# Moving the transposes of gathered embedding banks in a DLRM tower kernel

**Profiler page.** How to read it: one execution, slowest core, us unless ns; L and a number is a source line. 1 busy time by engine, 2 the same in 40 slices (tenths; PEclk the granted TensorE clock), 3 DMA queues, 4 the chain that set the end, 5 groups by cost and what they waited for, 6 DMA issues and landing times.

```text
span 353.3 us, 9973 instructions
## 1 busy us (share of the span) xinstructions
PE 329.5 (93%) x4250; PEld 318.5 (90%) x4250; DVE 261.5 (74%) x312; ACT 157.1 (44%) x287; POOL 240.6 (68%) x255
## 2 busy tenths in 40 slices
PE   0878789999999999999999999999999999998996
PEld 0877679999999999999999999999999999988984
DVE  4999988984699647994499656995499746991234
ACT  4669752335424363335424353334524353335323
POOL 5777777777777777777777777777777777771000
PEclk9989999999999999999999999999999999999999
DMA  7999525642356325461256325462256424420310
GB/s 208 381 340 328 133 68 164 170 116 56 80 156 187 98 69 142 110 186 50 70 158 196 103 65 143 96 205 53 70 149 165 138 71 123 105 61 18 91 42 2
DMA packets 32987, 45.60 MB, mean 129 GB/s; under 512 B 18887, under 2 KB 21071, under 8 KB 32942
## 3 DMA queue, kind: packets, MB, share of 16 engines
q1 hardware_dynamic: 24088, 27.13, 26.3%
q0 software_dynamic: 7936, 16.27, 16.9%
q10 hardware_dynamic: 918, 1.56, 1.4%
HBM read 38.73 MB, written 6.20 MB: 127 GB/s over the span
## 4 chain that ended last, share of the span: by engine, by line
PE 79%; POOL 11%; issue 4%; DMA 2%; ACT 1%; DVE 1%; ACTq 1%; DVEq 0%; POOLq 0%
PE ps_feat L516 20%; PE ps_feat L517 20%; PE ps_gram L533 14%; PE ps_mix L551 11%; POOL emb L467 11%; PE ps_feat L493 7%; PE ps_mix L585 4%; PE ps_mix L590 1%; DMA emb<-in_tbl,idx 1%; PE ps_mix L600 1%; DMA idx<-in_ids 1%; PE ps_feat L551 1%; ACTq L381 1%; ACT feat L667 0%; ACT h L697 0%
## 5 line engine op out<-in xcount | busy, mean ns | idle before, releaser
L467 POOL DMA_INDIRECT emb<-in_tbl,idx x248 | 239.9, 967 | 77.8 <-issue 74.4
L780 DVE TENSOR_TENSOR hot<-ids_row,ps_rows 128x1024 fp32r<-128x1024 int32 (+1 forms) x172 | 196.8, 1199 | 10.5 <-PE ps_feat L517 6.7
L516 PE MATMUL ps_feat<-hot,held_h 128*128 128x256 f32 x640 | 162.3, 293 | 14.1 <-DVE held_l L758 10.2
L517 PE MATMUL ps_feat<-hot,held_l 128*128 128x256 f32 x640 | 157.8, 285 | 0.0
L516 PEld LDWEIGHTS ps_feat<-hot,held_h 128*128 128x128 f32 x640 | 124.1, 194 | 17.9 <-issue 15.0
L517 PEld LDWEIGHTS ps_feat<-hot,held_l 128*128 128x128 f32 x640 | 124.4, 194 | 0.0
L667 ACT COPY feat<-ps_feat 128x512 f32<-128x512 f32 (+2 forms) x108 | 65.2, 615 | 115.1 <-PE ps_feat L517 60.6
L533 PEld LDWEIGHTS ps_gram<-feat 128*56 128x56 f32 x2048 | 54.8, 132 | 3.7 <-ACT feat L667 1.5
L533 PE MATMUL ps_gram<-feat 128*56 128x56 f32 x2048 | 57.0, 216 | 1.1 <-ACT feat L667 1.1
L493 PE MATMUL ps_feat<-ident,emb 128*128 128x128 f32 x248 | 38.0, 277 | 4.4 <-DMA emb<-in_tbl,idx 4.3
L680 ACT COPY gram<-ps_gram 120x432 f32<-120x432 f32 x64 | 33.3, 520 | 19.6 <-PE ps_gram L533 18.7
(11 more groups left out here) (113 smaller groups left out, 291.4 us busy)
## 6 DMA issues: line engine op xcount, KB each, us to landing
ids_row<-in_ids_h SPq DMA_DIRECT2D x40, 256.0 KB, 4.4
products_dram<-gram SPq DMA_DIRECT2D x30, 189.0 KB
held_raw<-in_held SPq DMA_DIRECT2D x8, 512.0 KB, 10.9
emb<-in_tbl,idx POOLq DMA_INDIRECT x248, 2.6
z_raw<-products_dram SPq DMA_DIRECT2D x84, 26.0 KB
held_raw<-in_held ACTq DMA_DIRECT2D x2, 512.0 KB, 4.8
dense<-in_dense_t SPq DMA_DIRECT2D x8, 128.0 KB
w1z_raw<-in_W_top SPq DMA_DIRECT2D x3, 234.0 KB
```

The costliest lines, as they stand in the source:

```text
L467: pool.indirect_dma_start(emb[:, h, f, :], None, table, bass.IndirectOffsetOnAxis(ap=idx[:, i * UNIT + h, f:f + 1].bitcast(u32), axis=0),) ...
L516: nc.tensor.matmul(dst, high[:, first + c, :], moving, start=q == 0 and c == 0, stop=False)
L517: ins = nc.tensor.matmul(dst, low[:, first + c, :], moving, start=False, stop=ends)
L780: nc.vector.tensor_tensor(hot[:, n % HOTS, 0:count, :], bass.AP(ids_row, o * UC, [[SLOTS * UC, HR], [0, count], [1, UC]]), row_nums[:, num ...
```

**Old kernel.**

- time, median of 3: 355.77 us (354.15 to 355.91)
- profiled execution, its own time: 355.19 us
- its span: 353.3 us, granted TensorE clock 0.995
- TensorE busy: 329.5 us (93%)
- TensorE busy from 74.4 to 315.0 us: 240.53 of 240.60 us
- VectorE, ScalarE, GpSimd busy: 261.5, 157.1, 240.6 us
- TensorE waiting for VectorE's `held_l`: 10.2 us, once
- TensorE waiting for gathered rows: 4.3 us in 3 places (at 20.79, 48.02 and 59.83 us: 2.42, 1.53, 0.35)
- last gather issued: 318.22 us
- last transposes begin: 323.93 us

**Task.**

```python
e = stack([tbl_f[ids[:, f]] for f in range(26)], axis=1)      # 2048 x 26 x 128
combined = concatenate([e, r_dense_x[:, None, :]], axis=1)    # 2048 x 27 x 128
z = einsum('bfd,bgd->bfg', combined, combined)[:, triu_i, triu_j]   # 351 pairs
h = concatenate([z, r_dense_x], axis=1)                       # 2048 x 479
h = maximum(h @ W_top1 + b_top1, 0)                           # 512
h = maximum(h @ W_top2 + b_top2, 0)                           # 256
y = h @ W_top3                                                # 2048 x 1
```

**Modification.** In every unit the four banks of half 0 are transposed in two places, banks 0 and 1 behind table 3 and banks 2 and 3 behind table 5, in place of one bank behind each of tables 0, 2, 4 and 6. In the six units that are neither first nor last, banks 4, 5 and 6 stand together directly ahead of the first product group; before, one stood behind the last table but one, one between parts of the first layer and one ahead of the products. With it, VectorE's second list for the next unit (`following[1:2]`) stands behind all of `l1`.

```diff
         after = {o: [] for o in tables}
-        for w in range(NB):
-            after[2 * w] += [rows[w]]
-        after[5] += [("dense", 0)]
+        after[3] += rows[0:2]
+        after[5] += rows[2:4] + [("dense", 0)]
         after[6] += z[:1]
         after[7] += z[1:]
...
         if whole:
-            after[end - 1] += rows[NB:NB + 1] + l1[:1] + following[:1]
-            after[end] += l1[1:2] + following[1:2] + rows[NB + 1:NB + 2] + l1[2:] + rows[NB + 2:NB + 3]
+            after[end - 1] += l1[:1] + following[:1]
+            after[end] += l1[1:] + following[1:2] + rows[NB:NB + 3]
         else:
             after[end] += following[:2] + rows[NB:NB + 2 if last else NB + 3]
```

**After the run.** Slower: a run takes 0.59% more time than it did.

The changed kernel took 357.0 us (median of 6 runs, 356.9 to 357.65), the kernel before 355.5 us beside it (6 runs, 354.15 to 356.33). The ratio is estimated at 1.0059, 95% interval [1.0043, 1.0076]: slower by some 2.1 us (1.5 to 2.7). The difference of the two medians, 1.5 us, lies at the lower end of that. The profiled execution took 356.9 us, with a span of 355.1 us (before 353.3) at the same granted clock, 0.995.

A forecast was written before the change was run, and what follows sets the result against it. TensorE was taken to bound the kernel from 60 us on; ring waits of 2.0 us plus product-copy waits of 1.7 less a gather wait of 0.4 gave +3.3, shaded to +2.9: 358.7 us, range 355.9 to 360.9.

The forecast's parts named there:

- the sum: Whole kernel: 2.0 + 1.7 - 0.4 = +3.3 us, shaded to +2.9 since VectorE's lists are almost as tight and hide a part.
- Grouping banks saves no TensorE time: Table products: a second bank directly behind the first costs 0.43 us, one standing alone 0.44, so leaving and re-entering costs nothing.
- The ring of three feature banks makes TensorE wait 0.15 us in each of sixteen places, 2.0 us: Half 0, two places per unit: TensorE waits some 0.15 us for ScalarE to empty the held bank, about 2.0 us in all.
- Three bank copies ahead of the first product copy cost 0.3 us in six units, 1.7 us: First product group: ScalarE's product copy ends at 3.3 us, the third group would start at 3.1; 1.7 us over six units.
- The gathers have slack where the banks move; one wait of 0.4 us is given back: Gathered rows of the moved banks: slack everywhere, and one wait for a gather in the second unit goes, saving 0.4 us.
- The way in which it isn't slower: neither wait shows: Both copies end while transposes and products still run; only the gather's wait goes: 355.4 us. Within 0.5% had chance 0.32.

**Why the prediction was right on the direction and close on the time, and where its sum was wrong.**

The prediction was 358.7 us (355.9 to 360.9), with a chance of 0.63 that it is slower by over 0.5%. Measured were 357.0 us for 355.5 before, ratio 1.0059 [1.0043, 1.0076], about +2.1 us by the ratio and +1.5 by the medians, where the sum had +3.3, shaded to +2.9. That it came so close is partly luck: 1.7 us for a wait that never came, and ring waits of which over half was hidden, stood in for a wait on VectorE and one on a gather that the sum lacked.

The kernel works in units, numbered 0 to 7; a bank is four gathered tables of 128 samples, banks 0 to 3 make half 0 of a unit and banks 4 to 7 half 1. A place is a spot in TensorE's stream where banks are transposed.

The main cause of the measured outcome: at its old places a transposed bank stood ahead of a wait of TensorE on another engine, or kept clear of one; gathered together, the banks leave these waits in the open. By the stretches from a unit's first table product to its first pair product, the loss is 2.17 us: 1.13 in units 2, 4 and 6, 0.63 in unit 1, 0.48 in units 3 and 5, and -0.07 in unit 7. Three of the runs show what takes it away. Bank 4 alone put back in units 2, 4 and 6 takes 0.82 us: VectorE's low parts `z_l`, the input of the first dense layer, set when TensorE goes on there. Half 0 put back in unit 1 takes 0.54 us: a gather. A shorter copy by ScalarE of the bank ahead of the transposes takes 0.64 us in units 3 and 5: the ring of three feature banks. That is 2.0 us in all.

- *Grouping banks saves no TensorE time.* Right. Twelve transposes in one place take 1.41 us, and the three banks took 1.42 in three places.
- *The ring of three feature banks makes TensorE wait 0.15 us in each of sixteen places, 2.0 us.* Right in its mechanism and near in the wait: 0.11 us with eight transposes and 0.21 with seven (0.90 and 0.89 us from first transpose to next product, where 0.79 and 0.68 do), some 1.9 us in the fourteen places of units 1 to 7. (0.15 us in sixteen places would be 2.4, not 2.0.) Wrong was that nearly all of it would show. The prediction took off 0.4 us, since VectorE's lists are almost as tight. With half 0 alone in two places, units 2 to 7 held 1.6 us of ring waits and grew by 0.62 us: the rest fell where TensorE would have waited for VectorE anyway. Unit 7 took no longer at all. When ScalarE's copy was cut from 0.68 to 0.41 us, by leaving out half the samples of two held banks, the places fell to 0.80 and 0.68 us and units 3 and 5 by 0.33 and 0.31 us, but in units 2, 4 and 6 the same cut changed nothing (28.64 to 28.66 us).
- *Three bank copies ahead of the first product copy cost 0.3 us in six units, 1.7 us.* This step failed: it measured 0. The first product copy begins 1.14 us behind the first pair product in both kernels. The estimate was that this copy would end 3.3 us behind the first transpose, and the third group of products want its bank at 3.1; it ended at 3.07. That is a difference of two estimates, 0.2 us and no larger than their error, which was rounded up to 0.3 and taken six times.
- *The gathers have slack where the banks move; one wait of 0.4 us is given back.* Half wrong. The wait of bank 1 in unit 1 went, but bank 3, which the change moves forward from table 6 to table 5, waited about 0.8 us for rows whose last gather had begun at 63.79 us; its transposes went on at 66.58. With only this unit's half 0 put back, its stretch fell from 31.55 to 31.01 us. Moves forward should have been checked one by one.
- *Missing: bank 4 stood ahead of a wait for VectorE.* In units 2, 4 and 6, VectorE's work on z_l begins 19.8 us behind the unit's first table product, whether TensorE comes early or late (19.85 before, 19.77 after, 19.85 with half 1 changed alone). Bank 4 stood ahead of it and cost little; moved behind the first layer it costs its 0.44 us in full. Half 1 changed alone made these units 0.46 us longer, half 0 alone 0.05 to 0.09, both together 0.37 to 0.39. Two changes confirm it: bank 4 alone put back gave 28.37 to 28.40 us, and VectorE's lowering cut to a quarter of its columns gave 28.35 to 28.38 with the order of the change, where the whole change had 28.65 to 28.67.
- *The way in which it isn't slower: neither wait shows.* It came true for the product copies, and for a part of the ring's waits, but not for the ring's waits in units 3 and 5.

The ring's wait and VectorE's lie one behind the other in the same unit, so they don't add: half 0 alone measured +0.28% [0.07, 0.49], half 1 alone +0.25% [0.08, 0.42], both +0.59%. Whole times can't tell how they combine, since each interval is nearly as wide as the effect; the stretches of the units can, and agree within 0.04 us from unit to unit of a kind in every run.

What stays open: the stretches of units 1 to 7 add up to more than the launches show. They give 2.17 us for the change, 1.38 for half 0 alone, 1.64 for half 1 alone and 0.90 to 1.79 for the other four kernels, and in all seven the difference of the medians is 0.7 to 1.1 us smaller. So a part that all share is not explained; it may lie ahead of unit 1, or in the one profiled execution of the kernel before. Unit 1 began at 52.40 to 52.65 us in the six profiles with half 0 in two places in unit 0, and at 53.03 and 53.49 us in the two with the old order. In all eight the last gather of unit 0 began at 44.45 to 44.65 us. The bank that needs it was transposed 2.8 to 3.1 us later in the six, and 3.5 us later in the kernel before; with half 1 changed alone it came late because the first pair products did, at 45.8 us for 43.7 to 44.05 in all others. So what differs is not when the gather was issued. Whether the order has a part in it wasn't tested.

The Trainium skill, "Perfetto Trace Analysis", section "Optimizing Tensor Performance", says that independent groups of products should rotate through different PSUM banks, so that emptying one overlaps the next group. The trace agrees, and adds how far a ring of three goes: with 0.79 us of other work in between, TensorE still waits 0.11 us for the bank whose copy takes 0.68 us, and with 0.68 us of other work 0.21.

**What to carry to other kernels.**

Work that moves cheaply about is filler: before it is gathered in one place, look at what each small piece stood in front of, above all a wait on an engine that delivers just in time, and at what each piece moved forward needs. In a ring of three buffers, two quick fills in a row expose the copy of the slow one before them, here by 0.11 to 0.21 us. How much of such a wait shows depends on the next wait behind it: with half 0 alone in two places, 0.62 of 1.6 us did. When effects are a tenth of a microsecond, compare the starts of the same instruction in every unit; the lists of waits and busy times don't show them.

**What the runs showed of the hardware.**

- Switching TensorE between transposes and products cost nothing that grouping could save: a bank of four is worth 0.43 to 0.44 us alone or in a row, although the product behind it shows 0.20 us to the next for the usual 0.12.
- A stop of 0.1 us in the stream isn't listed as idle time; it shows as a product of 0.39 us for 0.28 and a start that is late by so much.
- GpSimd issued a gather every 1.25 us for the most part in both kernels (1.27 in the mean). One landed 2.98 us behind its start in the changed kernel, and one 2.58 us with half 0 changed alone.
